# Routed rows carry the token, and the expert stages write finished rows

**Profile.** How to read it: one execution, slowest core, us unless ns; L and a number is a source line. 1 busy time by engine, 2 the same in 40 slices (tenths; PEclk the granted TensorE clock), 3 DMA queues, 4 the chain that set the end, 5 groups by cost and what they waited for, 6 DMA issues and landing times. The chain is left out here.

```text
span 835.1 us, 17197 instructions
## 1 busy us (share of the span) xinstructions
PE 560.9 (67%) x5170; PEld 457.0 (55%) x5171; DVE 480.7 (58%) x1659; ACT 394.0 (47%) x755; POOL 499.8 (60%) x497
## 2 busy tenths in 40 slices
PE   0098899710029995662799999999997820099980
PEld 0055557510029994331577777777776820099980
DVE  2378888359614441881777878788784950034422
ACT  1467776541014442353477777878775200034430
POOL 3556786217836664463777787878775617546660
PEclk9986767755559998796699999999999855589995
DMA  9970000001112221476123233232300001122216
GB/s 204 177 215 1 0 2 1 0 0 41 44 36 67 64 69 53 112 204 191 33 91 98 86 91 94 88 95 86 102 32 1 1 7 54 41 62 66 66 50 204
DMA packets 65650, 61.16 MB, mean 73 GB/s; under 512 B 6496, under 2 KB 58976, under 8 KB 63312
## 3 DMA queue, kind: packets, MB, share of 16 engines
q1 hardware_dynamic: 52624, 47.21, 22.4%
q0 software_dynamic: 4544, 9.35, 3.3%
q10 hardware_dynamic: 8448, 4.20, 1.8%
HBM read 35.49 MB, written 22.88 MB: 70 GB/s over the span
## 5 line engine op out<-in xcount | busy, mean ns | idle before, releaser
L1195 POOL TENSOR_TENSOR t_weighted<-t_weighted,t_top 128x1024 f32<-128x1024 f32 x96 | 181.1, 1894 | 51.8 <-DVE t_top L1155 36.3
L1217 ACT ACTIVATE t_probs<-t_turned 128x512 f32<-128x512 f32 x192 | 104.3, 601 | 17.9 <-PE t_turned L1096 17.9
L682 DVE COPY e_up_w<-w 128x512 f32 x78 | 33.4, 428 | 124.6 <-PE e_hid_bank L716 58.0
L653 POOL DMA_INDIRECT expert_out<-e_yt,e_number x78 | 84.2, 1079 | 34.6 <-issue 34.6
L1096 PE MATMUL t_turned<-ident,t_weighted 128*128 128x128 f32 x768 | 100.9, 274 | 0.5 <-ACT t_probs L1217 0.5
L708 PE MATMUL e_xT_bank<-ident,e_xt 128*128 128x128 f32 x78 | 22.9, 296 | 114.6 <-DMA e_xt<-slots 114.2
L533 POOL DMA_INDIRECT slots<-routed,slot x64 | 67.3, 1051 | 46.6 <-DVE slot L487 27.7
L1163 DVE CUSTOM_DVE_ANT_0 t_weighted<-t_score,table 128x256 f32<-128x256 f32 x256 | 93.3, 421 | 2.9 <-PE t_turned L1096 2.9
L1210 ACT ACTIVATE t_score<-t_score 128x1024 f32<-128x1024 f32 x64 | 65.3, 1020 | 54.1 <-PE t_score L1086 54.1
L716 PE MATMUL e_hid_bank<-e_xT,e_up_w 128*128 128x128 f32 x624 | 87.1, 285 | 0.3 <-DVE e_xT L671 0.3
L1096 PEld LDWEIGHTS t_turned<-ident,t_weighted 128*128 128x128 f32 x768 | 86.1, 141 | 2.2 <-POOL t_weighted L1195 0.8
(11 more groups left out here) (198 smaller groups left out, 1106.7 us busy)
## 6 DMA issues: line engine op xcount, KB each, us to landing
qs<-query_parts SPq DMA_DIRECT2D x48, 192.0 KB
ks<-key_parts SPq DMA_DIRECT2D x48, 192.0 KB
slots<-blank SPq DMA_DIRECT2D x2, 2515.5 KB, 27.0
e_xt<-slots SPq DMA_DIRECT2D x78, 64.5 KB, 1.8
query_parts<-p_split_q SPq DMA_DIRECT2D x16, 192.0 KB, 2.7
key_parts<-p_split_k SPq DMA_DIRECT2D x16, 192.0 KB, 3.8
values<-v_ones SPq DMA_DIRECT2D x16, 144.0 KB, 2.1
x<-in_L_attn_a_x ACTq DMA_DIRECT2D x8, 256.0 KB, 8.5
```

What stands on the lines that cost most here:

```text
L653: nc.gpsimd.indirect_dma_start(out=y_dram[:, :], out_offset=bass.IndirectOffsetOnAxis(ap=number[:, u:u + 1], axis=0), in_=yt[:, u, :], in_ ...
L1195: nc.gpsimd.tensor_tensor(view, view, tops[u % W][:, 0:heads].unsqueeze(2).broadcast_to((P, heads, (tile + 1) * P)), ALU.subtract).then_in ...
L1217: nc.scalar.activation(probs[u % 2][:, half * 512:(half + 1) * 512], turned_bank[half][:, :], ACT.Exp).then_inc(exped, 1)
```

**Old kernel.**

- time, median of 3 runs (lowest to highest): 837.19 us (835.32 to 838.6)
- the profiled execution: its time, its span: 837.17 us, 835.1 us
- busy over the span: PE 67%, PEld 55%, DVE 58%, ACT 47%, POOL 60%
- granted TensorE clock, mean: 0.827 of full
- DMA: 61.16 MB, mean 73 GB/s

**Computes.**

```python
x = x + attn_a(layernorm(x), ...)        # elementwise cosines, products, a small FFN
x = x + ffn(layernorm(x), W1, W2, Wg, bg)
x = x + attn_b(layernorm(x), ...)        # causal attention, 16 heads of 8
x = x + ffn(layernorm(x), W1, W2, Wg, bg)

def ffn(x, W1, W2, Wg, bg):              # 8 experts, hidden size 512, one expert per token
    logits = x @ Wg + bg
    one_hot = jax.nn.one_hot(jnp.argmax(logits, axis=-1), 8, dtype=x.dtype)
    h = jax.nn.gelu(jnp.einsum('td,edh->eth', x, W1), approximate=True)
    y = jnp.einsum('eth,ehd->etd', h, W2)
    return jnp.einsum('etd,te->td', y, one_hot)
```

**Modification.** A slot's row grows from C + 1 to 2 * C + 1 values: the normalised token, the token itself, and its number. block_a and attention_out write the token into the new middle part instead of x. In expert_tiles VectorE adds that part to the output of the second matmul, where ScalarE copied the output alone; the first expert stage scatters the sums to DRAM, from where project loads them into x, and the second one scatters them into the kernel's output. Rows of padding have a number past the last token and are dropped by the bounds check of the indirect DMA. A tile's slot buffer is given back after its addition instead of after the turning of the next tile. combine_and_store is taken out.

```diff
@@ -18,7 +18,7 @@
 NE, HID = 8, 512
 NHC = HID // P
 FOUR = 4
-ROW = C + 1
+ROW = 2 * C + 1
 SLOT_TILES = NT + NE - 1
 EPS = 1e-5
 ROUND = 1.5 * 2.0 ** 23
...
@@ -223,8 +224,8 @@
                 step = Steps(dve, steps["x"], c, 3)
                 dve.wait_ge(scaled_out, c + 1)
                 dve.wait_ge(xb_ready, c + 1)
-                step(nc.vector.tensor_tensor(part(x, c), part(y, c), part(xb, c), ALU.add))
-                stats_of("moe", x, c, step)
+                step(nc.vector.tensor_tensor(routed[:, c * CT:(c + 1) * CT, C:2 * C], tiles(y, c), tiles(xb, c), ALU.add))
+                stats_of("moe", routed, c, step)
                 step.end()
 
             in_steps(((products_of_q, 2), (norm_out, 3), (products_of_y, 1), (norm_in, 0), (x_of, 3), (x1_of, 1)))
@@ -324,8 +325,10 @@
                 def stage(c):
                     act.wait_ge(scales[n], 2 * c + 2)
                     for k in range(CT):
-                        to = part(dst, c, k) if dst is not routed else routed[:, c * CT + k, 0:C]
-                        last = nc.scalar.activation(to, part(src, c, k), ACT.Identity,
+                        to, of = part(dst, c, k), part(src, c, k)
+                        if n == "moe":
+                            to, of = routed[:, c * CT + k, 0:C], routed[:, c * CT + k, C:2 * C]
+                        last = nc.scalar.activation(to, of, ACT.Identity,
                                                     bias=offset[n][c % 2][:, k:k + 1], scale=rstd[n][c % 2][:, k:k + 1])
                     last.then_inc(ready, 1)
                 return stage
...
@@ -614,7 +617,7 @@
             def load_next(i, u):
 
 
-                sp.wait_ge(xT_sbuf, i * U + (u + 2))
+                sp.wait_ge(y_sbuf, i * U + (u + 1))
                 sp.dma_start(xt[:, u, :], slots_dram[bass.ds(i * (U * P) + (U + u) * P, P), :]).then_inc(loaded[u], 16)
 
             for u in range(U):
@@ -633,14 +636,7 @@
                     act.wait_ge(y_psum, j - 1)
                 nc.scalar.activation(hidT[:, u % 2, :], hid_bank[u % 2][:, :], ACT.Gelu_apprx_tanh).then_inc(hid_sbuf, 1)
 
-            def copy_y(j, u, turn):
-                act.wait_ge(y_psum, j + 1)
-                if later(j, U):
-                    act.wait_ge(passed, j - (U - 1))
-                    act.wait_ge(stored[u], turn * 16)
-                nc.scalar.copy(yt[:, u, :], y_bank[u % 2][:, 0:C]).then_inc(y_sbuf, 1)
-
-            in_steps(nc.scalar, ((gelu, 1), (copy_y, 2)))
+            in_steps(nc.scalar, ((gelu, 1),))
 
         @block.gpsimd
         def _(pool):
@@ -652,7 +648,7 @@
                                         ALU.add).then_inc(passed, 1)
                 nc.gpsimd.indirect_dma_start(
                     out=y_dram[:, :], out_offset=bass.IndirectOffsetOnAxis(ap=number[:, u:u + 1], axis=0),
-                    in_=yt[:, u, :], in_offset=None).then_inc(stored[u], 16)
+                    in_=yt[:, u, :], in_offset=None, bounds_check=TOK - 1, oob_is_err=False).then_inc(stored[u], 16)
 
             with nc.gpsimd.Fori(0, TURNS) as i:
                 for u in range(U):
...
@@ -681,7 +677,14 @@
                     dve.wait_ge(hid_psum, j - 1)
                 nc.vector.tensor_copy(up_w[u % 2][:, :], w["w1"][:, bass.ds(e * HID, HID)]).then_inc(up_ready, 1)
 
-            in_steps(nc.vector, ((copy_up_w, 0), (copy_number, 1), (copy_x, 0)))
+            def add_x(j, u, turn):
+                dve.wait_ge(y_psum, j + 1)
+                if later(j, U):
+                    dve.wait_ge(passed, j - (U - 1))
+                    dve.wait_ge(stored[u], turn * 16)
+                nc.vector.tensor_tensor(yt[:, u, :], y_bank[u % 2][:, 0:C], xt[:, u, C:2 * C], ALU.add).then_inc(y_sbuf, 1)
+
+            in_steps(nc.vector, ((copy_up_w, 0), (copy_number, 1), (add_x, 2), (copy_x, 0)))
 
         @block.tensor
         def _(pe):
@@ -731,33 +734,6 @@
             in_steps(nc.tensor, ((turn_x, 0), (up, 1), (down, 2)), load_experts)
 
 
-def combine_and_store(nc, x, y, y_rows, outputs_here, out_rows):
-
-    with ExitStack() as stack:
-        added = stack.enter_context(nc.semaphore("c_added"))
-        stored = stack.enter_context(nc.semaphore("c_stored"))
-        block = stack.enter_context(nc.Block())
-
-        @block.scalar
-        def _(act):
-            load_outputs(act, y, y_rows, outputs_here)
-
-        @block.vector
-        def _(dve):
-            for c in range(NCH):
-                tiles = slice(c * CT, (c + 1) * CT)
-                dve.wait_ge(outputs_here[c], 2 * 16)
-                nc.vector.tensor_tensor(x[:, tiles, :], x[:, tiles, :], y[:, tiles, :], ALU.add).then_inc(added, 1)
-
-        @block.sync
-        def _(sp):
-            for c in range(NCH):
-                tiles = slice(c * CT, (c + 1) * CT)
-                sp.wait_ge(added, c + 1)
-                sp.dma_start(out_rows[:, tiles, :], x[:, tiles, :]).then_inc(stored, 16)
-            sp.wait_ge(stored, 16 * NCH)
-
-
 def load_outputs(eng, y, y_rows, outputs_here):
 
     for c in range(NCH):
...
@@ -871,11 +847,10 @@
         @block.vector
         def _(dve):
             def add_and_norm(c):
-                step = Steps(dve, dve_step, c, 3)
+                step = Steps(dve, dve_step, c, 2)
                 dve.wait_ge(outputs_here[c], 16)
-                step(nc.vector.tensor_tensor(part(x, c), part(x, c),
-                                             y[:, c * CT:(c + 1) * CT, :].rearrange("p t c -> p (t c)"), ALU.add))
-                layer_norm_stats(nc, stats[c % 2], mv[c % 2], vare[c % 2], x, c, step, moments)
+                layer_norm_stats(nc, stats[c % 2], mv[c % 2], vare[c % 2], [part(x, c, k) for k in range(CT)], step,
+                                 moments)
                 step.end()
 
             def xn_of(c):
...
@@ -1375,25 +1353,26 @@
...
-            blank = inner.enter_context(nc.sbuf_tensor("blank", [P, SLOT_TILES, ROW], FP32))
+            blank = inner.enter_context(nc.sbuf_tensor("blank", [P, ROW], FP32))
             setup(nc, ins, x, blank, w, const, rows, x_here, loads)
 
             def load_later(sp):
 
 
                 for slots_dram in slots:
-                    sp.dma_start(slots_dram.rearrange("(t p) c -> p t c", p=P), blank[:, :, :]).then_inc(slots_empty, 16)
+                    sp.dma_start(slots_dram.rearrange("(t p) c -> p t c", p=P), blank[:, :].unsqueeze(1).broadcast_to(
+                        (P, SLOT_TILES, ROW))).then_inc(slots_empty, 16)
...
@@ -1426,8 +1405,7 @@
             routed = inner.enter_context(nc.sbuf_tensor("routed2", [P, NT, ROW], FP32))
             attention_out(nc, x, t2, routed, w, const, const["logits_bank"])
             route(nc, "r2_", routed, const, slots[1], slots_empty)
-        expert_tiles(nc, "e2_", w, const, slots[1], y_dram)
-        combine_and_store(nc, x3, t23, y_rows, outputs_here, out_rows)
+        expert_tiles(nc, "e2_", w, const, slots[1], out)
 
 
 def setup(nc, ins, x, blank, w, const, rows, x_here, loads):
...
```

More of the change, by code:

```diff
@@ L148, in stats_of @@
                 for k in range(CT):
-                    last = nc.vector.bn_stats(stats[n][:, k, :], part(src, c, k))
+                    of = part(src, c, k) if src is not routed else routed[:, c * CT + k, C:2 * C]
+                    last = nc.vector.bn_stats(stats[n][:, k, :], of)
                 step(last)
@@ L335, in _ @@
                       (normed("mid", t1, t2, normed_mid), 1), (hidden(3), 2), (normed("in", y, x, y_ready), 0),
-                      (cosines_of_q, 1), (normed("moe", routed, x, xn_ready), 3)))
+                      (cosines_of_q, 1), (normed("moe", x, x, xn_ready), 3)))
         @block.tensor
@@ L390, in number_tokens @@
 def number_tokens(nc, routed):
-    nc.gpsimd.iota(routed[:, :, C:ROW], pattern=[[P, NT], [0, 1]], base=0, channel_multiplier=1,
+    nc.gpsimd.iota(routed[:, :, 2 * C:ROW], pattern=[[P, NT], [0, 1]], base=0, channel_multiplier=1,
                    allow_small_or_imprecise_dtypes=True)
@@ L675, in copy_number @@
                     dve.wait_ge(stored[u], turn * 16)
-                nc.vector.tensor_copy(number[:, u:u + 1], xt[:, u, C:ROW]).then_inc(number_ready, 1)
+                nc.vector.tensor_copy(number[:, u:u + 1], xt[:, u, 2 * C:ROW]).then_inc(number_ready, 1)
             def copy_up_w(j, u, turn):
@@ L786, in part, with layer_norm_stats @@
     return a[:, first * C:(first + n) * C]
-def layer_norm_stats(nc, stats, mv, vare, src, c, step, moments):
+def layer_norm_stats(nc, stats, mv, vare, of, step, moments):
     for k in range(CT):
-        last = nc.vector.bn_stats(stats[:, k, :], part(src, c, k))
+        last = nc.vector.bn_stats(stats[:, k, :], of[k])
     step(last)
@@ L1259, in add_and_norm @@
                 dve.wait_ge(out_psum, c + 1)
-                step(nc.vector.tensor_tensor(part(x, c), out_bank[c % 2][:, :], part(x, c), ALU.add))
-                layer_norm_stats(nc, stats[c % 2], mv[c % 2], vare[c % 2], x, c, step, moments)
```

(19 more changed lines are left out.)

**Predicted.** The prediction took TensorE to bound both expert stages, and the change to close a slower loop through VectorE. Its sum was 837 + 76 + 2 - 17 - 5 = 893 us, range 873 to 935.

**Outcome.** The kernel now needs 4.6% more time.

The changed kernel takes 874.24 us (median of 4, 874.07 to 878.42) against 837.89 us for the kernel before (median of 4): ratio 1.046, interval 1.0421 to 1.0498. It is slower. The forecast was 893 us, range 873 to 935.

A forecast was written before the change was run, and what follows sets the result against it.

The forecast's parts named there:

- The expert stages are bound by TensorE and the change closes a loop through VectorE: Both expert stages: TensorE busy 8.00 of 8.00 us; up, down, the addition and copy_x would then wait on one another.
- The way to the other side: Expert stages: TensorE's queue hides the late copy_x, tiles stay at 1.92 us, total 815 us; chance of faster 0.05.
- 2.95 us against 1.92, +76 us: Expert stages: each tile takes 1.03 us more, for about 37 tiles in each of two stages, +76 us.
- +2 us, since the slot buffer is freed late: Expert stages: xt's slot is freed only after the addition and a doubled load must land in about one period, +2 us.
- -17 us for the combining stage: End of the kernel: without the combining stage, the end moves from 835.1 to near 818.5, -17 us.
- -5 us in the projection, where VectorE is busy 7.79 of 8.00 us: Projection: eight additions of 0.69 us leave a nearly full VectorE, -5 us.
- The clock stays up: Expert stages: full clock expected with TensorE some 65% busy; a fall to half in parts would add tens of us.

**Why the prediction was right in direction and too high by 19 us.**

The main cause of the slowdown is the place of the addition in VectorE's order. It waits for down, the second matmul group of a tile and the last of TensorE's step. Behind it stands copy_x, VectorE's copy of a later tile's turned tokens, which the next up (the first matmul group of a tile) needs. So up, down, addition and copy_x run one after the other for each tile: 2.80 us a tile where TensorE alone needed 1.99. With the kernel before changed in this alone (its output copy moved to that place on VectorE), the time went from 836.45 to 899.05 us, 61.9 us of it in the two expert stages; the full change lost 60.2 us there.

The Trainium skill, page PSUM — Partial Sum Buffer, section Engine vs sequencer instructions, says that VectorE's queue is strictly first in, first out, while TensorE's is 64 deep. The trace of the changed kernel agrees on the first: by its record copy_x's input was turned by 822.38 us, and copy_x began at 825.35, right behind the addition. No run here shows the depth.

Point by point, as the forecast had them:

- "The expert stages are bound by TensorE and the change closes a loop through VectorE": right, and shown. The way to the other side, that TensorE's queue hides the late copy_x, did not come about: TensorE idled 32.4 us in front of up over the run, where it had idled 0.3, and the two expert stages grew from 164.3 to 224.5 us.
- "2.95 us against 1.92, +76 us": the mechanism was right and this term was mis-sized; with the 2 us for the load it was 78 and measured 60.2. The tile before was 1.99 us, not 1.92: the count of 71 matmul records in one window of 8 us missed that every fourth tile, where the loop over the tiles turns round, takes about 2.27 us. In the changed kernel the fourth tile is no longer than the others (2.80 to 2.81 us), so this overhead now lies inside the stall. The tile after was 2.81 us, not 2.95: copy_x starts 0.20 us after the start of the addition, not 0.29, and the hand-over to TensorE is 0.08 us, so that 0.89 + 1.36 + 0.20 + 0.28 + 0.08 = 2.81. That is 0.82 us a tile where 1.03 was forecast.
- "+2 us, since the slot buffer is freed late": nothing. With the slot buffer given back as early as before, and nothing else mended, both stages kept their length (112.3 and 112.4 us). The late release closes a second loop of about 2.5 us a tile, hidden behind the first: with copy_x put ahead of the addition alone the kernel took 859.54 us, and only 20.9 of the 60.2 us came back in the stages; with both mended it took 826.41 us, and 54.6 us were back. (The two kernels with the early release add a constant tile in place of the token.)
- "-17 us for the combining stage": right, 16.3 us (from 21.18 to 4.90 us between the last store and the end).
- "-5 us in the projection, where VectorE is busy 7.79 of 8.00 us": mis-sized, and the window was not typical. From the projection's first load to attention's first scores VectorE was busy only 37.85 of 66.32 us before and 34.24 of 65.36 after, so most of the eight additions did not lie on the path: 1.0 us was gained. The four kernels with the change in this stage took 65.1 to 65.8 us there, the two without it 66.3 and 68.9. The first turning there came 1.2 us earlier (8.25 to 7.02 us after that load was issued). What sets the pace of the rest was not tried.
- "The clock stays up": right. The granted clock was 1.00, the upper of the two levels (2.4 GHz, not 1.2), in both stalled stages (from 245 to 353 us and from 760 to 868). But the premise, a TensorE some 65% busy, was not what the profile shows: its records cover 86.7 and 87.0 of these 108 us, 80%.
- Not forecast: the stretch up to the first expert stage was 4.1 us shorter. It is not credited to the change. In the four kernels with the changed code it is 240.0 to 245.0 us long, in the two without it 241.7 and 244.1. The stretch between the two expert stages is as uneven: 402.7 to 406.4 us in the four, 405.5 and 406.4 in the two, so of its 2.4 us only the 1.0 of the projection is clear.

In sum, 893 less 18 (stages), plus 1 and 3 (combining stage, projection and what follows it), less 4 (start) gives 875; measured 874.24. That the sum closes so well is in part luck, since its two last terms are no larger than what one and the same code varies by.

**What to carry to other kernels.**

An operation moved to an engine with time to spare was paid here not by its 0.29 us but by what stood behind it in that engine's order, 0.82 us a tile: put an operation that waits for the end of a step behind those that feed the next step. Write the loop that each wait closes and divide by the tiles it spans. There can be two, and mending the slower shows the next: here 2.80, then 2.5, then about 2.07 us. Take the period before from the starts of one repeated instruction over a whole turn of the loop, not from a count in a window.

**What the runs showed of the hardware.**

- VectorE started copy_x 0.20 us after the start of an addition whose record lasts 0.29 us (825.15, 825.35): records of neighbouring, independent instructions on one engine overlap by 0.09 us. So in a chain the spacing of starts is added up, not the durations.
- A row twice as wide cost a tile's load little: 128.5 KB landed in 2.1 us, 64.5 KB in 1.8 (medians of 78 loads).
- TensorE's granted clock stayed at 1.00 with a stall in every tile of 2.80 us, over 108 us in each of the two stages, with its records covering 80% of the time.
